# Attention scores on half of TensorE's rows: heads separated by row group instead of by zeros in the keys

**Profile.** How to read it: one execution, slowest core, us unless ns; L and a number is a source line. 1 busy time by engine, 2 the same in 40 slices (tenths; PEclk the granted TensorE clock), 3 DMA queues, 4 the chain that set the end, 5 groups by cost and what they waited for, 6 DMA issues and landing times.

```text
span 493.7 us, 8319 instructions
## 1 busy us (share of the span) xinstructions
PE 472.4 (96%) x2470; PEld 163.6 (33%) x2470; DVE 370.8 (75%) x481; ACT 329.6 (67%) x644; POOL 36.6 (7%) x102
## 2 busy tenths in 40 slices
PE   5688799999999999999999999999999999999997
PEld 5433133323232323323232323232323234344442
DVE  6888998888888888888887888888888864354442
ACT  1533577777777777777777777777777878744442
POOL 7025102200000000000000000000000000000000
PEclk8878899999999999999999999999999999999999
DMA  5383700020001000100110020001000007012220
GB/s 142 81 255 73 249 9 0 4 52 12 18 3 49 20 12 10 40 29 0 33 29 17 0 49 12 17 0 49 12 17 2 2 0 277 22 48 81 85 64 23
DMA packets 25682, 23.38 MB, mean 47 GB/s; under 512 B 3826, under 2 KB 22772, under 8 KB 25532
## 3 DMA queue, kind: packets, MB, share of 16 engines
q1 hardware_dynamic: 25224, 22.91, 15.9%
q10 hardware_dynamic: 436, 0.20, 0.1%
HBM read 14.30 MB, written 7.36 MB: 44 GB/s over the span
## 4 chain that ended last, share of the span: by engine, by line
PE 91%; DVE 3%; DMA 2%; ACT 1%; issue 1%; POOL 1%; SPq 0%; POOLq 0%; ACTq 0%
PE ps L894 26%; PE ps L918 25%; PE ps L879 22%; PE ps L946 6%; PE ps L953 6%; DVE negmax L702 2%; PE ps L905 1%; PE ps L838 1%; PE ps L899 1%; DMA k_buf<-k_rows 1%; PE ps L938 1%; DMA x_sb<-in_L_attn_x_dram 1%; POOL resid L401 0%; ACT split L462 0%; DVE ve L597 0%
## 5 line engine op out<-in xcount | busy, mean ns | idle before, releaser
L702 DVE TENSOR_REDUCE negmax<-ps 128x1 f32<-128x1024 f32 x256 | 301.0, 1219 | 59.5 <-PE ps L879 59.3
L513 ACT ACTIVATE probs<-ps 128x512 f32<-128x512 f32 x512 | 277.0, 595 | 94.6 <-PE ps L894 94.4
L894 PE MATMUL ps<-q_buf,k_buf 128*128 128x512 bf16 x512 | 158.5, 385 | 1.1 <-ACT probs L513 0.9
L879 PE MATMUL ps<-k_buf,q_buf 128*128 128x512 bf16 x512 | 135.8, 387 | 4.9 <-DVE negmax L702 4.0
L918 PE MATMUL ps<-probs,v_st 128*9 128x512 f32 x1024 | 133.7, 594 | 0.0
L894 PEld LDWEIGHTS ps<-q_buf,k_buf 128*128 128x128 bf16 x512 | 39.6, 97 | 149.9 <-ACT probs L513 126.0
L879 PEld LDWEIGHTS ps<-k_buf,q_buf 128*128 128x128 bf16 x512 | 49.5, 99 | 68.4 <-DVE negmax L702 12.1
L787 DVE TENSOR_TENSOR probs<-probs,gate_b 128x512 f32<-128x512 f32 x32 | 22.2, 692 | 29.4 <-ACT probs L552 29.4
L552 ACT ACTIVATE probs<-ps 128x512 f32<-128x512 f32 x32 | 19.0, 597 | 30.1 <-PE ps L946 30.1
L946 PE MATMUL ps<-h_t,w_sb 128*128 128x512 f32 x64 | 32.8, 594 | 0.0
L953 PE MATMUL ps<-probs,w_sb 128*128 128x512 f32 x64 | 32.4, 593 | 0.0
(11 more groups left out here) (99 smaller groups left out, 169.0 us busy)
## 6 DMA issues: line engine op xcount, KB each, us to landing
w_sb<-in_L_ffn_w_dram SPq DMA_DIRECT2D x16, 256.0 KB, 2.7
q_buf<-q_rows SPq DMA_DIRECT2D x32, 96.0 KB
k_buf<-k_rows SPq DMA_DIRECT2D x16, 192.0 KB, 3.1
gate_b<-gate_rows SPq DMA_DIRECT2D x1, 2048.0 KB, 8.6
q_rows<-split SPq DMA_DIRECT2D x3, 384.0 KB, 3.7
v_st<-v_all SPq DMA_DIRECT2D x8, 144.0 KB, 2.1
x_sb<-in_L_attn_x_dram SPq DMA_DIRECT2D x4, 256.0 KB, 4.7
q_buf<-mrow_sb SPq DMA_DIRECT2D x64, 2.0 KB
```

Source lines behind the costliest of these rows:

```text
L513: ac.activation(probs[:, kt % PRING, j, :], ps[:, col_bank(i, q, j), :], ACT.Exp, scale=SCALE).then_inc(s["exp_done"], 1)
L702: v.tensor_reduce(negmax[:, j // 2, j % 2, t:t + 1], row_scores[m % 2].rearrange("p a k -> p (a k)"), AX.X, ALU.max, negate=True).then_inc ...
L879: mm = pe.matmul(row_scores[m % 2][:, a, :], q_buf[buf][:, j // 2, t * P:(t + 1) * P], k_buf[buf // 2][:, j, a * 512:(a + 1) * 512], start ...
L894: pe.matmul(ps[:, col_bank(i, q, j), :], k_buf[buf // 2][:, j, kt * P:(kt + 1) * P], q_buf[buf][:, j // 2, :], start=True, stop=True).then ...
```

**Starting point.**

| what | value |
|---|---|
| time, median of 3 runs (lowest to highest) | 493.48 us (493.12 to 494.46) |
| span of the profiled execution | 493.7 us |
| PE (TensorE matmul) busy | 472.4 us, 96% |
| DVE (VectorE) busy | 370.8 us, 75% |
| ACT (ScalarE) busy | 329.6 us, 67% |
| mean granted TensorE clock | 0.978 of full |

**Task.**

```python
def _L0_attn_ref(x, w_q, w_k, w_v, w_o):
    ...
    q = q.reshape(B, S, NUM_HEADS, HEAD_DIM)     # 2, 1024, 16, 8
    k = k.reshape(B, S, NUM_HEADS, HEAD_DIM)
    v = v.reshape(B, S, NUM_HEADS, HEAD_DIM)
    scale = HEAD_DIM ** (-0.5)
    scores = jnp.einsum('bqhd,bkhd->bhqk', q, k) * scale
    weights = jax.nn.softmax(scores, axis=-1)
    out = jnp.einsum('bhqk,bkhd->bqhd', weights, v)
    concat = out.reshape(B, S, D_MODEL)
    return concat @ w_o.T
...
mod = (_silu(L0_c) @ L0_wmod).reshape(L0_c.shape[0], 6, 1, -1)
...
h = _layernorm(x, axis=-1) * (1 + ca) + sa
x = x + ga * _L0_attn_ref(h, L0_attn_w_q, L0_attn_w_k, L0_attn_w_v, L0_attn_w_o)
h = _layernorm(x, axis=-1) * (1 + cb) + sb
x = x + gb * _L0_ffn_ref(h, ...)
```

**Change tried.** Every score product now reads only the rows of its own head (48 for the row scores, 50 for the transposed scores), from partition 0 or 64, so the key buffer holds a pair of heads in one tile without zeros, and the fills and the transfers of zero rows go. Row tiles alternate between the two heads of a pair (`row_place`). The order of a step becomes: a row tile, heads 0 and 1, the values, a row tile, heads 2 and 3. Heads 0 and 1 (and 2 and 3) lie in different halves of the array's rows. The diff, without the list of semaphores and the waits of the loads at the start that go with the fills:

```diff
--- before.py
+++ after.py
@@ -60,6 +60,7 @@
     XB = KT * QH
     MT = QH * CT
     CHAIN = 11
+    COL_HEADS = [0, 1, 2, 3]
     RSQRT_BITS = 0x5F3759DF
     WARM = 40
     FRING = 4
@@ -109,10 +110,9 @@
         v_all = sb("v_all", [P, G, KT, QH, VC])
         v_st = sb("v_st", [P, 2, KT, QH, VC])
         q_buf = [sb(f"q_buf{n}", [P, 2, CH], BF16) for n in range(SLOTS)]
-        k_buf = [sb(f"k_buf{n}", [P, QH, S], BF16) for n in range(2)]
+        k_buf = [sb(f"k_buf{n}", [P, 2, S], BF16) for n in range(2)]
         negmax = sb("negmax", [P, 2, 2, CT])
         one_rows = sb("one_rows", [MROWS, 2, S], BF16)
-        zero_rows = sb("zero_rows", [MROWS, 2, CH], BF16)
         zeros = sb("zeros", [P, 2, CT])
         mparts = sb("mparts", [P, 2, 2, MROWS, CT], BF16)
         mrow_sb = [sb(f"mrow_sb{n}", [2 * MROWS * CT, P], BF16) for n in range(2)]
...
@@ -195,9 +195,13 @@
         TAIL_PIECES = {TAIL: ("turn", 0), TAIL + 1: ("proj", 0), TAIL + 2: ("turn", 1), TAIL + 3: ("proj", 1),
                        TAIL + 6: ("turn", 2), TAIL + 7: ("proj", 2), TAIL + 9: ("norm", 0), TAIL + 12: ("ff1", 0)}
 
-        def col_bank(i, q, j):
-
-            return (4, 5, 0, 1)[j] if in_tail(i, q) else 4 + j % 2
+        def col_bank(i, q, p):
+
+            return (4, 5, 0, 1)[p] if in_tail(i, q) else 4 + p % 2
+
+        def row_place(m):
+
+            return m // (2 * CT), m // 2 % CT, m % 2
 
         def in_tail(i, q):
             return type(i) is int and i > 0 and q >= TAIL
@@ -247,19 +251,16 @@
                 rows = (k_write if is_k else q_write)[b][channels, at_term:at_term + k, at:at + CH]
                 eng.dma_start(rows, src).then_inc(spilled[n], 16)
 
-        def load_q(eng, buf, g, half, first=False):
+        def load_q(eng, buf, g, half):
 
             for par in range(2):
                 src = q_rows.rearrange("(g r two) w n -> g two w r n", r=2, two=2)[g, par][:, :, half * CH:(half + 1) * CH]
                 eng.dma_start(q_buf[buf][HG * par:HG * par + ROWS, :, :], src).then_inc(q_in[buf], 16)
 
-                if not first:
-                    eng.dma_start(q_buf[buf][HG * par + ROWS:HG * par + ROWS + MROWS, :, :], zero_rows[:, :, :]).then_inc(q_in[buf], 16)
-
         def load_k(eng, buf, g):
             for par in range(2):
                 src = k_rows.rearrange("(g r two) w n -> g two w r n", r=2, two=2)[g, par]
-                eng.dma_start(k_buf[buf][HG * par:HG * par + ROWS, par::2, :], src).then_inc(k_in[buf], 16)
+                eng.dma_start(k_buf[buf][HG * par:HG * par + ROWS, :, :], src).then_inc(k_in[buf], 16)
 
         def stage_values(eng, buf, g):
             eng.dma_start(v_st[:, buf, :, :, :], v_all[:, g, :, :, :]).then_inc(v_in[buf], 16)
...
@@ -382,13 +382,8 @@
             pool.wait_ge(s["ident_made"], 1)
             pool.tensor_copy(ident_b[:, :], ident[:, :]).then_inc(s["ident_made"], 1)
 
-            for n in range(2):
-                pool.memset(k_buf[n][:, :, :].bitcast(F32), 0.0).then_inc(s["fills_made"], 1)
             pool.memset(one_rows[:, :, :], 1.0).then_inc(s["fills_made"], 1)
-            for n in range(SLOTS):
-                pool.memset(q_buf[n][:, :, :].bitcast(F32), 0.0).then_inc(s["q_cleared"], 1)
             pool.memset(v_all[:, :, :, :, HD:VC], 1.0).then_inc(s["v_ones"], 1)
-            pool.memset(zero_rows[:, :, :], 0.0).then_inc(s["q_cleared"], 1)
             pool.memset(ones[:, :], 1.0).then_inc(s["ones_made"], 1)
             pool.memset(zeros[:, :, :], 0.0).then_inc(s["ones_made"], 1)
             pool.wait_ge(s["ones_made"], 2)
@@ -503,20 +498,20 @@
 
             def step(i, q):
                 now = stream(i, q, LEAD_COL)
-                for j in range(QH):
+                for p in range(QH):
                     if now:
                         u, _, kt = now
-                        if j == 0:
+                        if p == 0:
 
                             ac.wait_ge(s["value_mm"], KT * u + kt + 1)
-                        ac.wait_ge(s["col_mm"], XB * u + kt * QH + j + 1)
-                        ac.activation(probs[:, kt % PRING, j, :], ps[:, col_bank(i, q, j), :], ACT.Exp,
+                        ac.wait_ge(s["col_mm"], XB * u + kt * QH + p + 1)
+                        ac.activation(probs[:, kt % PRING, COL_HEADS[p], :], ps[:, col_bank(i, q, p), :], ACT.Exp,
                                       scale=SCALE).then_inc(s["exp_done"], 1)
-                    if j == 1 and start_of(i, q - 1, LEAD_MA):
+                    if p == 1 and start_of(i, q - 1, LEAD_MA):
                         copy_max(0, stream(i, q - 1, LEAD_MA)[0] + 1)
-                    if j == 1 and start_of(i, q - 1, LEAD_MB):
+                    if p == 1 and start_of(i, q - 1, LEAD_MB):
                         copy_max(1, stream(i, q - 1, LEAD_MB)[0] + 1)
-                    if j == 3 and start_of(i, q, LEAD_ACC):
+                    if p == 3 and start_of(i, q, LEAD_ACC):
                         copy_acc(stream(i, q, LEAD_ACC)[0] + 1)
                 piece, n = PIECES.get(q, (None, 0))
                 if piece == "turn":
@@ -698,8 +693,8 @@
             def row_max(v_next, m):
 
                 v.wait_ge(s["row_mm"], MT * (v_next - 1) + m + 1)
-                j, t = m // CT, m % CT
-                v.tensor_reduce(negmax[:, j // 2, j % 2, t:t + 1], row_scores[m % 2].rearrange("p a k -> p (a k)"),
+                pair, t, par = row_place(m)
+                v.tensor_reduce(negmax[:, pair, par, t:t + 1], row_scores[m % 2].rearrange("p a k -> p (a k)"),
                                 AX.X, ALU.max, negate=True).then_inc(s["max_done"], 1)
 
             def normalise(u_next, b, quad, half):
@@ -863,35 +858,39 @@
 
             misc_b = misc.bitcast(BF16)[:, 0:CH]
 
-            def row_tile(i, q, m):
+            def row_half(i, q, m, a):
 
                 u, buf, _ = stream(i, q, LEAD_ROW)
-                j, t = m // CT, m % CT
-                if m == 0:
+                pair, t, par = row_place(m)
+                rows = slice(HG * par, HG * par + ROWS)
+                if m == 0 and a == 0:
                     loads = i + (q + LEAD_ROW) // STEPS + 1
-                    pe.wait_ge(q_in[buf], 64 * loads - 32)
+                    pe.wait_ge(q_in[buf], 32 * loads)
                     if q == -LEAD_ROW:
                         pe.wait_ge(s["k_filled"], 64)
                     if buf % 2 == 0:
                         pe.wait_ge(k_in[buf // 2], 32 * loads)
-                pe.wait_ge(s["max_done"], MT * u + m + 1)
-                for a in range(S // 512):
-                    mm = pe.matmul(row_scores[m % 2][:, a, :], q_buf[buf][:, j // 2, t * P:(t + 1) * P],
-                                   k_buf[buf // 2][:, j, a * 512:(a + 1) * 512], start=True, stop=True)
-                mm.then_inc(s["row_mm"], 1)
-
-            def col_tile(i, q, j):
+                if a == 0:
+                    pe.wait_ge(s["max_done"], MT * u + m + 1)
+                mm = pe.matmul(row_scores[m % 2][:, a, :], q_buf[buf][rows, pair, t * P:(t + 1) * P],
+                               k_buf[buf // 2][rows, pair, a * 512:(a + 1) * 512], start=True, stop=True)
+                if a == 1:
+                    mm.then_inc(s["row_mm"], 1)
+
+            def col_tile(i, q, p):
 
                 u, buf, kt = stream(i, q, LEAD_COL)
-                if kt == 0 and j == 0:
+                pair, par = COL_HEADS[p] // 2, COL_HEADS[p] % 2
+                rows = slice(HG * par, HG * par + ROWS + MROWS)
+                if kt == 0 and p == 0:
                     pe.wait_ge(s["m_rows_a"], 32 * (u + 1))
-                if kt == 0 and j == 2:
+                if kt == 0 and p == 2:
                     pe.wait_ge(s["m_rows_b"], 32 * (u + 1))
-                if in_tail(i, q) and j == 2:
+                if in_tail(i, q) and p == 2:
                     pe.wait_ge(s["max_done"], 2 + MT * U)
 
-                pe.wait_ge(s["exp_done"], XB * u + kt * QH + j + (-1 if in_tail(i, q - 1) else 1))
-                pe.matmul(ps[:, col_bank(i, q, j), :], k_buf[buf // 2][:, j, kt * P:(kt + 1) * P], q_buf[buf][:, j // 2, :],
+                pe.wait_ge(s["exp_done"], XB * u + kt * QH + p + (-1 if in_tail(i, q - 1) else 1))
+                pe.matmul(ps[:, col_bank(i, q, p), :], k_buf[buf // 2][rows, pair, kt * P:(kt + 1) * P], q_buf[buf][rows, pair, :],
                           start=True, stop=True).then_inc(s["col_mm"], 1)
 
             def turn_max(v_next, pair):
@@ -955,18 +954,15 @@
 
             def step(i, q):
                 col, row, value = stream(i, q, LEAD_COL), stream(i, q, LEAD_ROW), stream(i, q, LEAD_VALUE)
-                if col:
-                    col_tile(i, q, 0)
-                    col_tile(i, q, 1)
-                if value:
-                    value_tile(i, q)
-                if col:
-                    col_tile(i, q, 2)
-                    col_tile(i, q, 3)
-                if row:
-                    row_tile(i, q, 2 * row[2])
-                if row:
```

(25 more changed lines are left out.)

**Outcome.** New time over old: 1.056, so slower.

The changed kernel takes 522.33 us (median; 520.2 to 522.88), the kernel before 493.97 us beside it (493.12 to 494.79): 1.056 times as long, 95% interval 1.053 to 1.058, or +28 us.

The account below looks back on a forecast made before the run. The prediction took a ring of waits between TensorE and ScalarE to bound the steady loop: 3.05 - 2.94 = 0.11 us a step, times 117 steps, +13 us, nothing for fills and transfers, giving 507 us, range 488 to 534.

Parts of the forecast that it names:

- the ring: Steady loop of 117 steps: waits between TensorE and ScalarE set the step, about 3.05 us after the change against 2.94 before.
- Head 2 beside the row tile: Second row tile of a step: head 2's product starts beside the last row product, leaving 0.22 of 0.43 us.
- VectorE "doesn't set it": Steady loop: VectorE needs 2.4 us of each step, so it does not set the period.
- The saved time: Score products side by side: about 0.2 us of TensorE time saved a pair, beside the exponentials, so no gain.
- The prediction let the transposes vanish too: Steady loop: small transposes, which made the mean step 2.94 instead of 2.86 us, are hidden in the longer wait.
- the first 90 us were put at nothing: Outside the steady loop: the removed fills and zero-row transfers are off the path and count nothing.
- The faster outcome: Steady loop: earlier delivery from half rows or earlier head 1 release, step toward 2.55 us, up to 45 us less; faster 0.19.

**Why the prediction had the direction and the main mechanism right and the size wrong.**

The prediction forecast 507 us, +13 us, by a ring: exponentials of heads 2 and 3, then head 1, then the values, then (new) a row tile, then heads 2 and 3 again, each waiting for the one before. It held that running heads side by side saves nothing, since the saved TensorE time lies beside the exponentials. Measured were 522.33 us, +28 us. Of the 26.5 us between the two traces, 19.7 lie in 13 units of the loop (a unit is 8 steps), 1.5 us in each, where the forecast had 0.88, and 7 lie ahead of the loop, where it had nothing.

**The main cause is the new order of a step, above all the place of the second row tile.** That tile stands between the value products and heads 2 and 3, on the chain that sets the period, and the step of the loop went from 2.86 to 3.11 us. Shown in both directions: with the new order alone, on full rows, the step was 3.30 us and the time 537.8 us; with half rows and the old order the step was 2.86 us and the time 483.7 us, 11 us less than the kernel before beside it (494.9). So half rows by themselves, in all score products and with the old order, are a gain, and the order turned it into a loss. The second tile isn't all of it. With it alone moved back behind heads 2 and 3 the kernel took 508.0 us, and a unit 24.01 us instead of 25.25; with both tiles moved back a unit took 22.92. The other 1.09 us belong to the first tile, ahead of heads 0 and 1, which makes them wait for late maxima and transposes.

**Head 2 beside the row tile: right in effect.** The prediction took that head 2's product runs beside the row tile's last product, so that 0.22 of 0.43 us stay on the ring. The records even put its start beside the row tile's first product (264.61 against 264.60 us), but the exponential came 0.66 us later, 0.44 us after the second product's start. With head 2's product moved in program order between the two products, the exponential came 0.43 us after it, the step fell to 2.87 us and the time to 499.3 us. What counts for the consumer is the place in program order.

**A term that was too small: the ring, 3.05 us by the prediction, was 3.11 us.** From the row tile's start to the exponential it was 0.67 us (0.65 by the prediction), from there to head 1's release 1.14 (1.13), to the values 0.32 (0.30, rounded down from 0.33), and back to the row tile 0.98 (0.97). Over 8 steps this is 0.5 us of a unit, and over 13 units 6 us.

**The first step that failed: VectorE "doesn't set it".** On average that is so (2.4 of 3.1 us), but once in each unit VectorE also copies the accumulator (0.42 us), and its maxima come late. Before, both row tiles stood at the end of a step, where a late maximum met the slack beside the exponentials: the step of the copy was 0.05 us longer than the others. Now a row tile stands ahead of heads 0 and 1, and with TensorE's order fixed they wait too: the row tile waited 0.93 us for a maximum, and that step was 3.47 us, where the others are 3.11 (267.71 to 271.18 us), +0.36 us a unit, 5 us in all. With the second row tile alone moved back the same wait, 0.92 us for a maximum, was still there. That the copy is what makes the maxima late is read from the traces; no kernel was run without it.

**The saved time: in the shadow in most steps, not in all.** In the steps without transposes the prediction is borne out: 2.86 us with half rows and with full rows in the old order. But in the kernel before the steps with small transposes were longer, since TensorE had no room for them (it was busy 100 of 100 us between 200 and 300 us), and with half rows and the old order it had: 22.92 us a unit against 23.75, which is 11 us over 13 units. The prediction let the transposes vanish too, in a longer ring, and put them at 8 x (2.94 - 2.86) = 0.64 us of a unit; what a unit of the kernel before had above 8 x 2.86 us was 0.87. With that, 8 x 0.25 - 0.87 + 0.36 = 1.49 us is what a unit grew by; measured 1.50.

**The second step that failed, and the largest single term of the miss: the first 90 us were put at nothing.** The prediction counted nothing outside the steady loop, and 7 us were lost there. With row products on 48 rows and no other edit, the granted clock between 30 and 50 us was 0.50, 1.2 GHz; the kernels with full rows in the row products had 0.83 to 1.00 there, mostly 2.4 GHz. That kernel was 13 us late at the first copy. How the 7 us divide isn't settled: half rows with the old order were 3.3 us late at the first copy, the new order on full rows 1.6 us, which leaves between 3.3 and 5.4 us to the half rows. These are differences of single traces: the four kernels with all score products on half rows had the first copy at 87.4 to 94.9 us, against 84.05 before, and how the low clock spreads there was not followed further. (The Trainium skill, TensorE: Matmul & The Clock Gate, Part 1, says that a hardware monitor sets the clock by how busy the engine has been. The trace agrees that the clock is full in the dense loop and falls in places ahead of it, but between 30 and 50 us busy time doesn't tell the kernels apart in that way: 9.4 to 10.0 of 10 us at the low clock, where each product also takes longer, 7.3 to 8.4 with full rows.)

**The faster outcome** that the prediction named, signals that come earlier from half the rows or an earlier release of head 1, did not show: the exponential starts 0.43 us after the product's start on 128 rows and on 50 rows alike, and head 1's weights are released 1.14 us after that exponential's start, where it was 1.13 us before.

**What to carry to other kernels.**

When an in-order engine feeds another through two buffers, draw the ring of waits before reordering: work put between the last link and its consumer is paid in full, work put into the wait costs nothing, and a saving inside the wait is worth nothing but in the steps that have no wait, as here those with transposes. Products on half of the array's rows gained 2% here once both kinds of product used them and the order left the ring alone. Used in the column products only, they gained nothing in the time (493.7 against 495.0 us, within the noise); used in the row products only, which don't run side by side there, they cost 6%, in changes of the array's shape and in a lower clock at the start. An instruction that can be late once in a while belongs behind, not ahead of, those that the ring needs.

**What the runs showed of the hardware that was not expected.**

- A product's signal follows program order. With two row products and then head 2's in the program, the consumer started 0.66 us after head 2's recorded start; with head 2 second, 0.43 us. (The Trainium skill, TensorE: Matmul & The Clock Gate, Part 3, What overlaps and what doesn't, has matmuls start and end in program order. The signals agree; the recorded starts, 264.60, 264.61 for the third in the program and 264.83 us for the second, don't. No run here tells whether the start or only its record is out of order.)
- The granted clock depends on the rows that the row products read, also where the other rows would hold zeros: between 30 and 50 us it was 0.50 with that one edit, 0.50 to 0.67 in all five kernels with 48 rows, and 0.83 to 1.00 in the three with 128. In the dense loop it was 1.00 with either.
- A change between row products and column products costs 0.10 us more when only one of them reads half of the rows, in both directions: 0.54 instead of 0.44 us, and 0.96 instead of 0.86 us. The same 0.96 us stand between row products and a transpose of 16 columns where all read 128 rows, and the value products, on 128 rows, show no such price ahead of column products on 50.
